# Four walks over a graph's edges: SyncE's single-row copies moved from two walks and put in an engine loop in the others, 39 columns made by TensorE in place of 26

**Profile.** One profiled execution on the slowest core, in us unless ns is written; L12 is line 12 of the kernel. 1 busy time (PEld: TensorE's weight loads), 2 busy tenths in 40 slices (PEclk: granted clock), 3 DMA queues, 4 the chain that ended last, 5 costly groups with the idle time before them and its releaser, 6 DMA issues. The chain is left out here.

```text
span 8793.5 us, 66896 instructions
## 1 busy us (share of the span) xinstructions
PE 2259.0 (26%) x13249; PEld 2020.2 (23%) x13249; DVE 5059.1 (58%) x9945; ACT 1343.1 (15%) x3452; POOL 4185.6 (48%) x4345
## 2 busy tenths in 40 slices
PE   6000000143443334300000035333333023333320
PEld 5000000133443333300000024333333023333320
DVE  7556665686776679856666656445444144444423
ACT  0111111210000034300000023111111011111112
POOL 2555555455665520355555534545544165455532
PEclk8555555555555555555555567666666556666655
DMA  9444444333333358444455421222222022222211
GB/s 334 146 146 143 146 158 142 98 100 96 108 109 101 100 205 295 152 157 162 160 160 161 160 72 49 79 73 79 80 72 74 22 71 80 72 84 75 78 51 40
DMA packets 347840, 1031.28 MB, mean 117 GB/s; under 512 B 104869, under 2 KB 173825, under 8 KB 339998
## 3 DMA queue, kind: packets, MB, share of 16 engines
q0 software_dynamic: 163168, 393.18, 16.3%
q1 hardware_dynamic: 127906, 346.70, 11.9%
q10 hardware_dynamic: 56348, 287.12, 8.2%
HBM read 599.35 MB, written 427.39 MB: 117 GB/s over the span
## 5 line engine op out<-in xcount | busy, mean ns | idle before, releaser
L814 POOL DMA_INDIRECT rows<-table,src x3028 | 2874.1, 949 | 2502.6 <-DVE psA L1415 1212.5
L1051 PE MATMUL psA<-aux,ebuf 128*128 128x136 f32 x3822 | 738.3, 347 | 1260.5 <-issue 984.0
L727 POOL DMA_INDIRECT by_src<-ebuf,place x784 | 768.8, 981 | 554.8 <-DVE place L1423 311.5
L1051 PEld LDWEIGHTS psA<-aux,ebuf 128*128 128x128 f32 x3822 | 677.6, 254 | 1316.6 <-issue 1316.6
L1426 DVE SCALAR_TENSOR_TENSOR psA<-psA,cont,dstf 128x128 f32<-128x128 f32 (+1 forms) x2349 | 837.4, 357 | 82.4 <-remote 46.2
L1426 DVE SCALAR_TENSOR_TENSOR sums<-sums,cont,psA 128x128 f32<-128x128 f32 (+1 forms) x1512 | 520.1, 344 | 443.8 <-DMA dstf<-spread_wide 382.6
L1415 DVE TENSOR_TENSOR ebuf<-psA,indeg 128x896 f32<-128x896 f32 x273 | 287.5, 1085 | 802.3 <-PE psA L1051 443.8
L912 PE MATMUL psA<-attr,sums 128*128 128x49 f32 x1568 | 406.0, 403 | 743.7 <-DVE attr L1605 743.7
L912 PEld LDWEIGHTS psA<-attr,sums 128*128 128x128 f32 x1568 | 396.9, 326 | 760.2 <-DVE attr L1605 760.2
L2235 DVE TENSOR_TENSOR_SCAN psA<-rows,psA 128x1980 f32<-128x1980 f32 x112 | 480.1, 4286 | 3.9
L1066 PE MATMUL psA<-dstf,ones 128*128 128x512 f32 x10 | 9.9, 1112 | 1775.3 <-DVE dstf L2392 1775.3
(11 more groups left out here) (376 smaller groups left out, 6487.0 us busy)
## 6 DMA issues: line engine op xcount, KB each, us to landing
dstf<-spread_wide SPq DMA_DIRECT2D x168, 924.0 KB
states<-sums ACTq DMA_DIRECT2D x150, 952.0 KB, 3.7
rows<-by_src SPq DMA_DIRECT2D x55, 1035.0 KB, 5.1
states<-sums ACTq DMA_DIRECT2D x56, 1008.0 KB
spread_wide<-sums SPq DMA_DIRECT2D x56, 924.0 KB, 24.6
states<-sums ACTq DMA_DIRECT2D x56, 903.0 KB
msg<-table SPq DMA_DIRECT2D x3072, 0.5 KB
rows<-table,src POOLq DMA_INDIRECT x3028
```

The lines of the kernel that those rows point to most:

```text
L727: pool.indirect_dma_start(by_src[:, :], bass.IndirectOffsetOnAxis(ap=place[:, s, j:j + 1], axis=0), payload[:, s, j, :], None).then_inc(so ...
L814: pool.indirect_dma_start(rows[:, at:at + GW[ph]], None, table[ph][:, :], bass.IndirectOffsetOnAxis(ap=src[:, g * B + j:g * B + j + 1], ax ...
L1051: m = pe.matmul(marked_rows, marks[(KG * n + q) % NM][:, b, :], aux[:, k, :], start=k == 0, stop=k == NB - 1)
```

**Old kernel.**

| | us |
|---|---|
| median of 3 runs (range) | 8779.1 (8776.8 to 8819.5) |
| the profiled execution, its span | 8795.2, 8793.5 |
| busy: VectorE, GpSimd, TensorE, ScalarE | 5059.1, 4185.6, 2259.0, 1343.1 |
| first wide walk, 235 to 1690 us of the span: length, VectorE busy, GpSimd busy | 1455, 869.8, 753.4 |
| second wide walk, the stretch 3900 to 4950 us: length, VectorE busy, GpSimd busy, its gathers | 1050, 652.9, 567.7, 602 |
| first GAT walk, the stretch 6790 to 6960 us ahead of its last two turns: length, VectorE busy, GpSimd busy | 170, 6.4, 0.0 |
| mean of one gather by GpSimd (L814) | 0.949 |
| SyncE's copies in a GAT walk, 1536: first from 5431 us, last near 6957 us; each | 0.99 |
| the last turns of phase 2: starts of GpSimd's gathers | 5013.6, 5039.8, 5062.6, 5085.8 |

**Reference program.**

```python
def _gat_layer(x, src, dst, W, a_s, a_d, b, num_nodes):
    h = (x @ W).reshape(num_nodes, H, C)
    e = leaky_relu(alpha_src[src] + alpha_dst[dst], 0.2)
    m = segment_max(e, dst); e = exp(e - m[dst])
    alpha = e / segment_sum(e, dst)[dst]
    msg = h[src] * alpha[:, :, None]
    return segment_sum(msg, dst).reshape(num_nodes, H * C) + b
# L0: w = sigmoid(relu((x[dst]-x[src]) @ W1 + b1) @ W2 + b2); segment_sum(w * (x[dst]-x[src]), dst)
# L2: scores = sum(q[src] * k[dst]) / sqrt(HD) + edge_bias; softmax by dst; segment_sum(v[src] * attn, dst)
```

**Change tried.** The single-row copies leave phases 0 and 2 altogether, on SyncE and on ScalarE, and GpSimd gathers all 14 columns of turn 54 there. In phases 3 and 4 SyncE still copies 12 columns, in an engine loop (`Fori`) over the 128 partitions: row numbers are read from a list laid out along one partition, the rows go from the table in DRAM to a buffer in DRAM, and one last DMA brings that into the tile. TensorE makes the last column of 39 turns (3 to 53, but for each fourth) where it made 26, into two PSUM places by turns; VectorE writes the marks in an even stream of about 5.25 pieces a turn, up to some turns ahead.

```diff
@@ -33,8 +33,7 @@
 ITEM = 138
 TURN = {0: 0, 2: 1, 3: 2, 4: 3}
 SIDE = 54
-SIDE_COLS = {0: 10, 2: 10, 3: 12, 4: 12}
-ACT_COLS = {0: 0, 2: 4, 3: 0, 4: 0}
+SIDE_COLS = {3: 12, 4: 12}
 
 
 HEADS = [1, 4, 8, 4, 4]
...
-        marked_rows = psA[:, 2560:2696]
+        marked_rows = [psA[:, 2560:2696], psA[:, 3584:3720]]
         wanted_by_all = psA[:, 3072:3072 + P]
-        apart = psA[:, 3072 + P:3072 + 2 * P]
+        apart = psA[:, 2048 + P:2048 + 2 * P]
         held = psA[:, 2048:2048 + B * D].rearrange("p (b d) -> p b d", d=D)
         heldS = psA[:, 0:B * ROW].rearrange("p (b d) -> p b d", d=ROW)
...
@@ -460,11 +463,27 @@
 
         def marked(ph, g):
 
-            return ph >= 3 and 3 <= g < NG and row_slot(ph, g) == 1
-
-        def marked_turns(ph, g=NG):
-
-            return sum(marked(q, k) for q in TURN if q < ph for k in range(NG)) + sum(marked(ph, k) for k in range(g))
+            return ph >= 3 and 3 <= g < SIDE and g % 4 != 2
+
+        MARKED = sum(marked(3, k) for k in range(NG))
+        CHUNKS = MARKED * KG
+        ASK_AT = 4
+
+        def marked_before(ph, g):
+
+            return sum(marked(ph, k) for k in range(g))
+
+        def asked_at(ph, n):
+
+            return (KG + 1) * (MARKED * (ph - 3) + n) + 1 - (KG - ASK_AT if n else 0)
+
+        def made_at(ph, n, q):
+
+            return (KG + 1) * (MARKED * (ph - 3) + n) + q + 2 + int(q >= ASK_AT and n < MARKED - 1)
+
+        def chunks_by(g):
+
+            return min(CHUNKS, -(-21 * (g + 1) // 4))
 
         def slot_columns(ph, s, g=NG):
 
@@ -477,7 +496,7 @@
 
         def side_gathered_at(ph):
 
-            return 16 * sum(B - n - ACT_COLS[q] for q, n in SIDE_COLS.items() if q <= ph)
+            return 16 * sum(B - n for q, n in SIDE_COLS.items() if q <= ph)
 
         def free_at(ph, g):
 
@@ -611,14 +630,23 @@
                     sp.wait_ge(tab_saved, 16 * KG * TURN[ph])
                     sp.wait_ge(n_kept, (2 if ph == 2 else 3) * KG)
 
-            def side_rows(ph, parts):
-
-                w, at, n = GW[ph], SIDE * B, SIDE_COLS[ph]
-                for p in parts:
-                    sp.load(numbers_of[0:n], src[p:p + 1, at:at + n])
+            def side_rows(ph):
+
+                w, at, n, k = GW[ph], SIDE * B, SIDE_COLS[ph], ph - 3
+                listed = msg[0:1, 0:P * n].bitcast(I32)
+                sp.dma_start(side_list[k], src[:, at:at + n]).then_inc(side_listed, 16)
+                sp.wait_ge(side_listed, 32 * k + 16)
+                sp.dma_start(listed, side_list[k].rearrange("p n -> (p n)").rearrange("(o m) -> o m", o=1)).then_inc(side_listed, 16)
+                sp.wait_ge(side_listed, 32 * k + 32)
+                numbers = listed.rearrange("o (p n) -> o p n", n=n)
+                by_place = side_rows_by_turn.rearrange("(p n) w -> p n w", n=n)
+                with sp.Fori(0, P) as i:
+                    sp.load(numbers_of[0:n], numbers[:, bass.ds(i, 1), :])
                     for j in range(n):
                         node = sp.snap(numbers_of[j])
-                        sp.dma_start(side_tile[ph][p:p + 1, j * w:(j + 1) * w], table[ph][bass.ds(node, 1), :]).then_inc(side_landed[ph], 16)
+                        sp.dma_start(by_place[bass.ds(i, 1), j, :], table[ph][bass.ds(node, 1), :]).then_inc(side_landed[ph], 16)
+                sp.wait_ge(side_landed[ph], 16 * P * n)
+                sp.dma_start(msg[:, 0:n * w], side_rows_by_turn.rearrange("(p n) w -> p (n w)", n=n)).then_inc(side_in, 16)
 
             for ph in range(6):
 
@@ -661,7 +689,7 @@
                     sp.dma_start(dflat[:, 0:CH * 4], view.rearrange("p c d -> p (c d)")).then_inc(slim_in, 16)
                     if ph in SIDE_COLS:
                         side_open(ph)
-                        side_rows(ph, range(P))
+                        side_rows(ph)
 
                 if ZW[ph] == ROW:
                     for g in range(NG):
@@ -670,10 +698,6 @@
                                      view[:, g * B:(g + 1) * B, :].rearrange("p b d -> p (b d)")).then_inc(dst_landed[g % 2], 16)
                         if ph == 1 and g < NG - 1:
                             low_digits(g + 1)
-                        if ph in SIDE_COLS and g == 1:
-                            side_open(ph)
-                        if ph in SIDE_COLS and 1 <= g < SIDE - 1:
-                            side_rows(ph, range((g - 1) * P // (SIDE - 2), g * P // (SIDE - 2)))
                 if ph == 0:
                     sp.wait_ge(ends1_copied, 1)
                     sp.dma_start(ends_src.rearrange("(b p) o -> b (p o)", p=P), endT).then_inc(ends1_saved, 16)
@@ -802,7 +826,7 @@
                     for g in range(NG):
                         s = row_slot(ph, g)
                         if s is None:
-                            for j in range(SIDE_COLS[ph] + ACT_COLS[ph], B):
+                            for j in range(SIDE_COLS[ph], B):
                                 pool.indirect_dma_start(side_tile[ph][:, j * GW[ph]:(j + 1) * GW[ph]], None, table[ph][:, :],
                                                         bass.IndirectOffsetOnAxis(ap=src[:, g * B + j:g * B + j + 1], axis=0)).then_inc(side_gathered, 16)
                             continue
@@ -1040,15 +1064,23 @@
                     pe.wait_ge(n_stage, KG * (ph + 1))
                     if ph == 4:
                         pe.wait_ge(own_kept, KG)
-                    for n in range(marked_turns(ph, 0), marked_turns(ph)):
-                        pe.wait_ge(marks_made, (KG + 1) * n + 1)
+
+                    def spread_wanted(n):
+
+                        pe.wait_ge(marks_made, asked_at(ph, n))
                         pe.matmul(wanted_by_all, ones[:, :], wanted, start=True, stop=True).then_inc(marks_read, 1)
-                        pe.wait_ge(marked_out, n)
+
+                    spread_wanted(0)
+                    for n in range(MARKED):
+                        if n >= 2:
+                            pe.wait_ge(marked_out, MARKED * (ph - 3) + n - 1)
                         for q in range(KG):
-                            pe.wait_ge(marks_made, (KG + 1) * n + q + 2)
+                            if q == ASK_AT and n < MARKED - 1:
+                                spread_wanted(n + 1)
+                            pe.wait_ge(marks_made, made_at(ph, n, q))
                             for b in range(KB):
                                 k = q * KB + b
-                                m = pe.matmul(marked_rows, marks[(KG * n + q) % NM][:, b, :], aux[:, k, :], start=k == 0, stop=k == NB - 1)
+                                m = pe.matmul(marked_rows[n % 2], marks[(KG * n + q) % NM][:, b, :], aux[:, k, :], start=k == 0, stop=k == NB - 1)
                             m.then_inc(marks_read, 1)
 
                 if ph >= 3:
@@ -1310,28 +1341,15 @@
                     act.activation(chain_gate.rearrange("p (f b) -> p f b", b=B + 1)[:, :, 1:B + 1],
                                    cont[:, g * B:(g + 1) * B].unsqueeze(1).to_broadcast([P, F, B]), ACT.Copy).then_inc(gates_ready, 1)
 
-                def side_rows(parts):
-
-                    w, lo, n = GW[ph], SIDE_COLS[ph], ACT_COLS[ph]
-                    for p in parts:
-                        act.load(numbers_of[0:n], src[p:p + 1, SIDE * B + lo:SIDE * B + lo + n])
-                        for j in range(n):
-                            node = act.snap(numbers_of[j])
-                            act.dma_start(side_tile[ph][p:p + 1, (lo + j) * w:(lo + j + 1) * w], table[ph][bass.ds(node, 1), :]).then_inc(side_landed[ph], 16)
-
-                if ph == 2:
-                    act.wait_ge(src_in, 48)
-                    act.wait_ge(tab_saved, 16 * KG * TURN[ph])
-
                 def keep_marked(t):
 
-                    n = marked_turns(ph, t)
+                    n = marked_before(ph, t)
                     row = turn_rows(ph, t)[:, B - 1, :]
-                    act.wait_ge(marks_read, (KG + 1) * (n + 1))
+                    act.wait_ge(marks_read, made_at(ph, n, KG - 1))
                     act.wait_ge(rows_used, free_at(ph, t))
                     act.activation(row[:, 0:132].rearrange("p (h d) -> p h d", h=4)[:, :, 0:32],
-                                   marked_rows[:, 0:D].rearrange("p (h d) -> p h d", h=4), ACT.Copy)
-                    act.activation(row[:, 132:136], marked_rows[:, 132:136], ACT.Copy).then_inc(marked_out, 1)
+                                   marked_rows[n % 2][:, 0:D].rearrange("p (h d) -> p h d", h=4), ACT.Copy)
+                    act.activation(row[:, 132:136], marked_rows[n % 2][:, 132:136], ACT.Copy).then_inc(marked_out, 1)
 
                 if ph >= 3:
                     act.wait_ge(n_stage, KG * (ph + 1))
@@ -1375,8 +1393,6 @@
                                       sums[:, s * B * W:(s + 1) * B * W]).then_inc(sums_saved[s], 16)
                         if marked(ph, g + 1):
                             keep_marked(g + 1)
-                        if ph == 2 and g < SIDE - 2:
```

(59 more changed lines are left out.)

**After the run.** Run time went up by 14.6%.

The changed kernel takes 10065.8 us (median of 10 runs, 10001.7 to 10110.0), the kernel before 8777.9 (10 runs): 1.146 times as long, 95% interval 1.143 to 1.149. The profiled execution has a span of 10059.3 us, where before had 8793.5.

A forecast was written before the change was run, and what follows sets the result against it. It took GpSimd's gathers to bound a wide-walk turn (17.6 us) and the made column a GAT turn (25 us). Savings of 680 + 330 + 40 = 1050 us gave 7730 us, range 7400 to 8200.

The forecast's parts named there:

- The step that failed: GAT walks: the looped single-row copies finish under the others' time, so VectorE's 332.7 us wait goes, 330 us saved.
- The rival I named: GAT walks: the loop's copy takes 1.3 us against 0.99, both walks end 480 us later, 9060 us; slower 0.04.
- The wide walks: Without SyncE's and ScalarE's single-row copies, 390 us saved in the first and 320 in the second, 680 after 24 more gathers.
- The term that was mis-sized: Wide walks: a turn without copies, bounded by GpSimd's 14 gathers at 17.6 us, takes about 18.5 and 18.2 us.
- The 39 columns: GAT walks: more made columns load TensorE and VectorE, the two-deep pipeline takes them off the latency path; 40 us saved.

**Why the prediction was wrong.**

The forecast was 7730 us (7400 to 8200), faster with a chance of 0.95. Measured were 10065.8 us, slower by 15%.

**The main cause.** SyncE's single-row copies in the two GAT walks (phases 3 and 4) became slower, not faster, because their destination moved from SBUF to DRAM and, for a smaller part, because they went into a loop. VectorE waits for the last of them at turn 54 of each walk: 332.7 us before, 1990.5 after, in two waits. With no single-row copies at all the kernel took 8168.9 us, 0.914 of the kernel before beside it.

**The step that failed: that the loop, which fetches less code, would finish under the others' time, and VectorE's wait for the rows would go (330 us to be gained).** The 1536 copies of a walk took 1526 us before (0.99 us each) and 2337 after (1.52). Of the 811 us more, 506 are the destination in DRAM, the split into 16 packets included, and 305 the loop: with the loop unrolled and the destination kept, they took 2032 us. The forecast priced the loop by code fetched and never priced the new destination. In a stretch without gathers the copy instruction takes 0.23 us into one SBUF partition, 0.63 into DRAM from unrolled code and 0.67 into DRAM in the loop, where the destination's address is a register too. A row of 136 words into DRAM makes 16 packets where the same row into a partition made 2. The Trainium skill, "DMA: Bandwidth & Descriptors", section "Why a DMA increments its semaphore by 16 and not by 1", says that a copy runs on the largest number of engines, up to 16, that divides the slowest dimension of both sides; a row of 136 words cut into 8 by 17 would give 8 engines, and 137, a prime, one. The trace agrees: 8 pieces and 8 increments would make the 16 packets, and with 137 words there were 2. But that split was the small part: with rows of 137 words the instruction still took 0.61 us, a walk's copies took 2235 us where they had taken 2337, VectorE's waits were 1778.0 us, and the kernel took 9934.0 us, 1.112 of the kernel before beside it. Writing the rows into the tensor they are read from changed nothing that is clear of the noise (10068.8 us beside 10109.1). What is left is the DRAM destination itself, some 0.33 us an instruction: 0.61 - 0.23 - 0.045, where 0.675 - 0.63 = 0.045 is taken for the second address. Why SyncE needs it was not settled, and no run wrote from a loop into SBUF.

**The loop.** The branch is little of its price: in a stretch without gathers a pass of 12 copies ends with some 0.4 us for counting, branch and the gap behind it, 54 us in a walk, and its load of row numbers is 0.35 us shorter than in the unrolled code. The Trainium skill, "Advanced Engine Details and Errata", section Control Flow Timing, puts a compare-and-branch at about 108 ns; in this trace the branch takes 45 ns and 0.24 us of issue follow it, more than the page's figure, but once in 13.09 us. What the loop adds to every copy is one register move (6144 moves where there were 3072 at the copy's line). Unrolled into DRAM against the loop, a copy in the quiet takes 0.83 and 0.95 us, 0.13 us more. In most of the time in which GpSimd gathers, each of SyncE's instructions holds it for 0.70 us or a multiple, in both kernels, so an added instruction is dear there. While the walk's gathers went, a copy took 1.12 us on average before, 1.67 into DRAM from unrolled code, 2.15 in the loop. That the move rather than the rest of the loop makes the difference is read from these counts, and no run took it away alone. Code fetched did fall, from 314 packets of 8 KB to 169 on one instruction queue, and unrolling raised it again to 243 while the kernel got faster: fetching less was worth less than the moves cost. That the gathers cause the 0.70 us pace rests on their going together in time, with 4 to 5 us between them; no run took the gathers away, and in the wide walks there are stretches in which gathers go and VectorE's instructions follow each other at the quick pace.

**The rival I named** was slower copies from the loop's registers and branch: 1.3 us each, ending at 9060 us. The direction was right, the size still too small (1.52 us), and the chance of 0.04 far too low. Its mechanism covers only the smaller part, 305 of the 811 us; the destination in DRAM was in neither the forecast nor the rival, though the diff shows it. The trace of before had the instruction's time into SBUF, 0.23 us in the quiet, and nothing in it priced the new kind of copy.

**The wide walks: right in direction, half in size.** The forecast was 680 us from taking SyncE's 25 copies a turn (and ScalarE's 10) out of the two wide walks, phases 0 and 2. The walks gave 360: the first gather of the first GAT walk came at 5070.0 us in place of 5429.9, and the kernel before with this part alone was 331 us faster (0.964 of the kernel before beside it). So the copies did hold the walks up; how much of it was SyncE's and how much ScalarE's, no run parted. Afterwards ScalarE waits 15.2 us for VectorE between two groups of exponentials in good turns, as in the last turns of before, here in the second wide walk:

```profile
4425.82 0.27 ACT L1373 ACTIVATE psA<-df 128x120 f32<-128x120 f32 x1 [15.18 <-DVE df L1431]
```

The term that was mis-sized is the turn: 18.5 and 18.2 us, GpSimd's 17.6 and a little, where 1223 / 56 = 21.8 and 1140 / 56 = 20.4 were measured. The forecast also took 26.0 us a turn for the first walk before, from a stretch that ran on behind the last gather; from first to last gather it was 1372 / 56 = 24.5. The gathers themselves did take 17.5 us a turn. What came on top is GpSimd's wait for a row buffer, 230.1 us in the first walk and 163.0 in the second.

VectorE is late in such turns because its short instructions, which add up the sums and the next turn's destination rows, lose their pace. They follow each other every 0.26 us in one part of a turn and every 1.40 us in another, twice the 0.70 us of SyncE's slow pace. Here a turn of the second wide walk, with what GpSimd loses behind it:

```profile
4430.19 0.35 DVE L1442 SCALAR_TENSOR_TENSOR sums<-sums,cont,psA 128x136 f32<-128x136 f32 x1
4430.45 0.35 DVE L1442 SCALAR_TENSOR_TENSOR psA<-psA,cont,dstf 128x128 f32<-128x128 f32 x1
...
4438.40 0.36 DVE L1442 SCALAR_TENSOR_TENSOR sums<-sums,cont,psA 128x136 f32<-128x136 f32 x1 [1.04 <-issue]
4439.80 0.36 DVE L1442 SCALAR_TENSOR_TENSOR psA<-psA,cont,dstf 128x128 f32<-128x128 f32 x1 [1.04 <-issue]
...
4463.20 0.94 POOL L838 DMA_INDIRECT rows<-table,src  x1 [14.08 <-DVE psA L1431]
```

In the first wide walk VectorE also stands still for up to 9.96 us in some turns, and GpSimd loses 18.35 us after this one:

```profile
1095.99 0.36 DVE L1442 SCALAR_TENSOR_TENSOR psA<-psA,cont,dstf 128x128 f32<-128x128 f32 x1 [9.96 <-remote]
...
1125.46 0.94 POOL L838 DMA_INDIRECT rows<-table,src  x1 [18.35 <-ACT psA L1367]
```

A turn bounded by one engine's busy time takes that time only if the other keeps its pace; with two row buffers these delays of VectorE became waits of GpSimd. What ended the wait of 9.96 us stays open. By the code VectorE waits there for TensorE's count of the edges' sources, whose last product in the trace ends near 1083.6 us; the wait for the destination rows stands one instruction earlier, and the queue that loads them moved nothing from 1084 to 1096. No run tested what makes VectorE slow or stops it.

**The 39 columns: nearly cancelling, as said.** 40 us were forecast; the GAT walks from first to last gather took 1343 and 1344 us before, 1335 and 1343 after. TensorE's half more products and VectorE's half more marks came with some 10 us less over both walks; no run changed the columns alone.

**What to carry to other kernels.**

Price a copy by its issuing instruction, in a stretch where the engine is alone, and price it again when the destination's memory, its shape or its addresses change. Here 1536 copies of 544 bytes were bound by that time and not by bytes: the quiet stretches moved about 1 GB/s. A loop in place of unrolled code changes the instructions per item too; here, with the engine at 0.70 us an instruction for much of a walk, the loop cost 305 us a walk though it fetched less code. When a stream of such copies is the last arrival of a stage, its slowing goes into the time one for one, while its speeding up gives only what is left until the next limit: here all the copies together were worth less than letting GpSimd gather the turn (24 gathers of 1.25 us), with which the kernel took 8168.9 us.

**What the runs showed of the hardware.**

- SyncE's DMA instruction for one row of 544 bytes: 0.23 us into an SBUF partition, 0.61 into DRAM on one ring, 0.67 into DRAM split in 8, with both addresses in registers; 0.63 split in 8 with one.
- In the GAT walks, from 4 to 5 us after GpSimd begins a run of indirect gathers until 4 to 5 us after the last, SyncE's instructions, register moves among them, take 0.70 us or a multiple each; otherwise a copy's moves take 0.03 to 0.07 us. In parts of the wide walks VectorE's short instructions come 0.70 or 1.40 us apart where they otherwise come 0.26 us apart. What the engines share then is not known.
- In the quiet SyncE's load of 12 registers from SBUF takes 1.03 us in the unrolled code before, 1.26 in the unrolled code that copies into DRAM, and 0.92 in the loop.
